# First input and first weights of two stages made in the stage before

## The chip, the cores and the metric

One core of a Trainium2 chip runs the whole kernel. The metric is the device time of one execution in microseconds, the median of several runs. All arithmetic results are float32; large products are made of three matmuls each ("split" products, below).

## What is computed

Two transformer layers on x of 16 sequences of 256 rows of 512 columns, each layer an attention and a dense part. In short:

```python
# layer 0: gamma, scale and shift come from silu(cond) @ Wada.T + bada
x = x + attn(ln(x) * (scale1 + 1) + shift1) * gamma1        # 16 heads of 32, normalised q and k
h = gelu_tanh((ln(x) * (scale2 + 1) + shift2) @ Wfc1.T + bfc1)   # 2048 hidden columns
x = x + (h @ Wfc2.T + bfc2) * gamma2
# layer 1: w * (1 + cond @ tw.T) scales the root-mean-square norm
h = ada_rms(x, cond, ln1_w, ln1_tw)
q, k, v = h @ Wq.T, h @ Wk.T, h @ Wv.T                       # 8 heads of 64, one k and v; rotary positions
x = x + softmax(rope(q) @ rope(k).T / 8) @ v @ Wo.T
h = ada_rms(x, cond, ln2_w, ln2_tw)
x = x + (silu(h @ Wg.T) * (h @ Wu.T)) @ Wd.T
```

## The kernel before

Four stages run one after the other: attention_l0 (names a0 or a_), mlp_l0 (m0 or m_, "the dense layer"), attention_l1 (a1 or a_) and mlp_l1. The attentions work on one sequence of 256 rows at a time (16 batches), the dense layer on 512 rows (8 blocks). Between stages x goes through DRAM.

Each stage has its own SBUF and PSUM tensors, semaphores and a program for each engine. `semaphores` (L43 to L54) clears a stage's semaphores and lets all engines wait for each other at its end; SP reaches that point only when the stage's last stores have landed. So no instruction of a stage starts before the last store of the one before.

The order on each engine is written by hand: `body(b)` lists one iteration's work for one engine, and `over_batches` calls it for each b, one or two iterations beyond both ends. Work of neighbouring batches is mixed in one iteration: while batch b has its softmax, b+1 and b+2 get their projections and norms, and b-1 its output. Iterations 14 to 16 of attention_l0 thin out (no batch is left to start); iteration 16 is called the drain. In the drain the conditioning matrices of the later stages are made as well: `section_product` and `section_fold` on PE, with `take_rows` and `by_feature` on DVE between them, for eight sections, of which 3 to 7 lie in the drain, their loads at iteration 15.

A split product multiplies high parts and low parts: weights and inputs are split by ACT (`round` L123, a copy to the reduced format, "high") and DVE (`rest` L128, the difference, "low"), and `split_products` (L97 to L99) makes three matmuls. The 2048 x 512 weights of the dense layer come in 16 pieces of 256 to 768 KB, in an order by their first use.

The dense layer's front for one block is: load x (`load_front`, L1276), statistics (L1438), root on POOL (L1323), normalise (L1451), transposes on PE (L1397), modulate and high on ACT (L1360, L1366), low on DVE (L1456). For block 0 all that stands at the head of the stage. A block then has 16 steps; step s holds up product s and down product s-3, 12 matmuls each; the up products alternate between two PSUM banks, which the activation on ACT (L1351) empties. At the end DVE adds the bias (L1466), POOL multiplies by gamma and adds the residual (L1328, L1331), and SP stores (L1291) and loads the next residual (L1286, two buffers for four tiles). The second attention has the same kind of front (L1610, L1957 to L1971, L1824, L1708, L1714, L1976) and projects with weights in four pieces (a_qkv) and two (a_out). The first attention ends in the projection (L99), a bias on DVE (L1031), two operations on POOL (L414, L417) and the store (L316).

## Time and profile before

| What | us |
|---|---|
| median of 3 runs | 3126.01 (3123.32 to 3126.7) |
| profiled execution, its own time | 3125.0 |
| its span, first to last instruction | 3122.8 |
| PE busy | 2970.6 |
| mean granted TensorE clock, share of full | 0.979 |

The profile is of one execution. A row of its timeline gives the start and length in us, the engine, the line, the operation with what it writes and reads, and in brackets how long the engine was idle before and what ended that. SPq and ACTq are DMA issues; xN at the end joins N equal instructions. Times within the span can be compared across engines.

### The profile page before, as it was taken

The numbers are of one execution on the slowest core, as the hardware profiler recorded it, in microseconds if no ns is written. First come the engines' busy times: TensorE is split into PE (matmuls) and PEld (weight loads), VectorE is DVE, ScalarE is ACT, GpSimd is POOL, SyncE is SP. The second block draws the span as 40 slices with busy tenths as digits, with TensorE's granted clock in tenths as the row PEclk, the third lists the DMA queues.
The fourth block names the chain that finished last, engine by engine and source line by source line (L and its number), as shares of the span: only waits on it lengthen the run. The fifth ranks groups of instructions, "written<-read, shape, count | busy, mean of one in ns | idle before, by whom it ended". The sixth has DMA issues, their size and how long they took to land. (4 is left out here: it accounts for less than half of the span.)

```text
span 3122.8 us, 45398 instructions
## 1 busy us (share of the span) xinstructions
PE 2970.6 (95%) x16020; PEld 2351.4 (75%) x16020; DVE 1342.9 (43%) x3634; ACT 1312.1 (42%) x3273; POOL 883.9 (28%) x744
## 2 busy tenths in 40 slices
PE   6899999996999999999599999699999999999999
PEld 4677777764787777787477777488887888888887
DVE  5777777764322222221366665343233332222222
ACT  4777777774322323222266666432222232111111
POOL 3788888872011111011255555200000000000000
PEclk9999999998999999999799999899999999999999
DMA  3011111125011110011211111411111141111111
GB/s 138 28 45 49 49 49 49 48 84 195 1 48 48 48 48 15 33 48 34 88 44 47 64 61 57 156 41 68 55 54 54 55 152 51 68 41 41 41 41 41
DMA packets 90847, 185.39 MB, mean 59 GB/s; under 512 B 10304, under 2 KB 12992, under 8 KB 88192
## 3 DMA queue, kind: packets, MB, share of 16 engines
q1 hardware_dynamic: 80544, 159.16, 14.9%
q10 hardware_dynamic: 10080, 23.34, 2.1%
q8 instruction: 130, 2.13, 0.3%
q14 instruction: 93, 0.76, 0.1%
HBM read 131.01 MB, written 51.45 MB: 58 GB/s over the span
## 5 line engine op out<-in xcount | busy, mean ns | idle before, releaser
L97 PE MATMUL m_psU<-m_hh,m_up_high 128*128 128x512 f32 x1024 | 409.7, 400 | 4.3 <-DVE m_hl L1456 4.3
L97 PE MATMUL m_psD<-m_down_high,m_uh 128*128 128x512 f32 x1024 | 405.6, 396 | 0.0
L98 PE MATMUL m_psU<-m_hl,m_up_high 128*128 128x512 f32 x1024 | 405.5, 396 | 0.0
L99 PE MATMUL m_psD<-m_down_high,m_ul 128*128 128x512 f32 x1024 | 405.4, 396 | 0.0
L99 PE MATMUL m_psU<-m_hh,m_up_low 128*128 128x512 f32 x1024 | 405.0, 396 | 0.0
L98 PE MATMUL m_psD<-m_down_low,m_uh 128*128 128x512 f32 x1024 | 405.0, 396 | 0.0
L2422 DVE TENSOR_TENSOR m_u<-m_psU,m_gate 128x512 f32<-128x512 f32 x128 | 88.6, 692 | 633.7 <-PE m_psU L99 633.6
L1351 ACT ACTIVATE m_act<-m_psU,m_b 128x512 f32<-128x512 f32 x128 | 88.0, 688 | 470.1 <-PE m_psU L99 470.0
L1460 DVE TENSOR_TENSOR m_ul<-m_act,m_uh 128x512 fp32r<-128x512 f32 x128 | 100.3, 784 | 381.0 <-ACT m_uh L1354 380.8
L510 ACT ACTIVATE a_prob<-a_prob,a_nmax 128x256 f32<-128x256 f32 x512 | 253.2, 498 | 25.9 <-DVE a_nmax L998 25.9
L408 POOL TENSOR_TENSOR a_prob<-a_prob,a_rd 128x512 f32<-128x512 f32 x208 | 232.9, 1138 | 107.4 <-DVE a_rd L1008 106.4
L2282 ACT ACTIVATE m_gate<-m_psG 128x512 f32<-128x512 f32 x128 | 76.6, 599 | 437.1 <-PE m_psG L99 437.1
L97 PE MATMUL a_psF<-a_qkv_high,a_hh 128*128 128x512 f32 (+1 forms) x640 | 244.9, 383 | 11.7 <-DVE a_qkv_low L128 6.5
L2287 ACT ACTIVATE m_uh<-m_u 128x512 fp32r<-128x512 f32 x128 | 81.0, 633 | 384.4 <-DVE m_u L2422 384.4
L97 PEld LDWEIGHTS m_psU<-m_hh,m_up_high 128*128 128x128 f32 x1024 | 192.7, 188 | 55.7 <-DVE m_hl L1456 10.3
L99 PE MATMUL a_psF<-a_qkv_high,a_hl 128*128 128x512 f32 (+1 forms) x640 | 231.9, 362 | 0.0
L98 PE MATMUL a_psF<-a_qkv_low,a_hh 128*128 128x512 f32 (+1 forms) x640 | 231.7, 362 | 0.0
L99 PEld LDWEIGHTS m_psU<-m_hh,m_up_low 128*128 128x128 f32 x1024 | 192.8, 188 | 47.1
L99 PEld LDWEIGHTS m_psD<-m_down_high,m_ul 128*128 128x128 f32 x1024 | 192.5, 188 | 47.1
L98 PEld LDWEIGHTS m_psD<-m_down_low,m_uh 128*128 128x128 f32 x1024 | 192.5, 188 | 46.3
L97 PEld LDWEIGHTS m_psD<-m_down_high,m_uh 128*128 128x128 f32 x1024 | 192.3, 188 | 46.5
L98 PEld LDWEIGHTS m_psU<-m_hl,m_up_high 128*128 128x128 f32 x1024 | 192.8, 188 | 45.0
(191 smaller groups left out, 5843.1 us busy)
## 6 DMA issues: line engine op xcount, KB each, us to landing
a_xin<-x SPq DMA_DIRECT2D x32, 512.0 KB, 4.6
a_xres<-x SPq DMA_DIRECT2D x64, 256.0 KB, 4.2
x<-a_y SPq DMA_DIRECT2D x64, 256.0 KB, 2.0
m_xin<-x SPq DMA_DIRECT2D x64, 256.0 KB, 5.0
m_xres<-x SPq DMA_DIRECT2D x64, 256.0 KB, 5.3
x<-m_y SPq DMA_DIRECT2D x64, 256.0 KB, 2.0
hidden<-m_h SPq DMA_DIRECT2D x8, 1024.0 KB, 5.0
x3h<-m_y SPq DMA_DIRECT2D x32, 256.0 KB, 2.2
```

The costliest lines, as they stand in the source:

```text
L97: eng.matmul(out, stat[0], mov[0], start=first, stop=False)
L98: eng.matmul(out, stat[0], mov[1], start=False, stop=False)
L99: return eng.matmul(out, stat[1], mov[0], start=False, stop=last)
L408: pool.tensor_tensor(p, p, rd[:, h % NP, :].unsqueeze(2).to_broadcast([P, TB, L]), ALU.mult)\
L510: ins = act.activation(prob[:, h % NP, qc, :], prob[:, h % NP, qc, :], ACT.Exp, scale=-1.0, bias=nmax[:, h % NP, qc:qc + 1], accum_out=den ...
L1351: act.activation(act32[:, j % 2, :], psU[j % 2][:, :], ACT.Gelu_apprx_tanh, bias=b1[:, j:j + 1]).then_inc(act_ready, 1)
L1460: dve.tensor_tensor(ul[:, j % 4, :], act32[:, j % 2, :], uh[:, j % 4, :].bitcast(F32), ALU.subtract).then_inc(ul_ready, 1)
L2282: act.activation(gate[:, j % 2, :], psG[:, :], ACT.Silu).then_inc(gate_ready, 1)
L2287: act.activation(uh[:, j % 4, :], u32[:, j % 2, :], ACT.Copy).then_inc(uh_ready, 1)
L2422: dve.tensor_tensor(u32[:, j % 2, :], psU[:, :], gate[:, j % 2, :], ALU.mult).then_inc(u32_ready, 1)
```

## The change

Two new classes, `DenseInput` and `AttentionInput`, hold the tensors, semaphores and steps of a stage's front, and are handed to the stage before. The tensors of a0 are put in another order in SBUF, so that the dense layer's input and its up weights lie where a0's tensors are dead by then.

```diff
+        if b.value() == B - 2:                    # a0, SP
+            for t in range(dense.TT):
+                dense.load(sp, scratch["x1"], At(0, 0), t)
         if b.value() == B - 1:
             sp.wait_ge(v_ready, B * TB)
-            for i in range(EARLY, NM):
-                load_section(i)
+            load_section(3)
+            load_section(4)
+            for n in range(3):
+                dense.weights.load(sp, n)
...
+        if b.value() == B - 2:                    # a0, POOL, after even(b, 6)
+            dense.roots(pool, At(0, 0))
...
+        if b.value() == B:                        # a0, ACT, after output_high(b - 1, 3)
+            act.wait_ge(feat_ready, 5)
+            for c in range(CC):
+                dense.modulate(act, section_bank(2 + c % 2), At(0, 0), c)
+                dense.high(act, At(0, 0), c)
+            for n in range(3):
+                dense.weights.round(act, n)
...
+        if i > EARLY:                             # a0, PE, section_product
+            pe.wait_ge(row_ready, i)
...
         if b.value() == B:                        # a0, PE, ahead of values(b - 1, 3)
+            dense.transposes(pe, section_bank(2), ident, At(0, 0), 0)
+            dense.transposes(pe, section_bank(3), ident, At(0, 0), 1)
...
+        if b.value() == B - 2:                    # a0, DVE, after score_max(b, 7)
+            dense.statistics(dve, At(0, 0), 0)
+            dense.statistics(dve, At(0, 0), 1)
...
+        if b.value() == B - 2:                    # a0, DVE, after score_max(b, 11)
+            for t in range(dense.TT):
+                dense.normalise(dve, At(0, 0), t)
...
-        for t in range(TT):                       # m0, SP
-            load_front(At(0, 0), t)
+        for n in range(EARLY, len(weights.order)):
+            weights.load(sp, n)
...
+    def load_next():                              # m0, SP, at the end of block 7's body
+        for n in range(TAKEN):
+            attend.weights.load(sp, n)
+    def load_next_input():                        # m0, SP, at b = 8, ahead of back(7, t)
+        sp.wait_ge(up_ready, NB * NJ)
+        for i in range(2):
+            attend.load(sp, scratch["x2"], At(0, i))
...
+        if b.value() == NB and s < TB:            # m0, POOL
+            attend.root(pool, At(0, 0), s)
...
-                for t in range(TT):
+                for t in range(TT if b.value() < NB else TB):
                     residual(b - 1, t)
...
+        if b.value() == NB and s == OUT_AT - 1:   # m0, PE; ACT has modulate and high there
+            pe.wait_ge(act_ready, NB * NJ)
+            for pair in range(2):
+                attend.transposes(pe, psU[pair], ident, At(0, 0), pair)
...
+    def last_residual(t):                         # m0, DVE, after attend.low
+        dve.wait_ge(y_bias, done)
+        dve.tensor_tensor(y[:, t, :], y[:, t, :], gamma[:, t // TB, :], ALU.mult).then_inc(last_gamma, 1)
+        dve.wait_ge(res_loaded[t % 2], 32 * (NB - 1) + 16 * (t // 2 + 1))
+        dve.tensor_tensor(y[:, t, :], y[:, t, :], xres[:, t % 2, :], ALU.add).then_inc(last_ready, 1)
```

Further: products 3 and fold 3 move from the drain to the end of iteration 15; two folds get other banks, and each product of the drain waits for the take of the one before it; the second half of the m transposes (c = 2, 3) stands after the projection of the first 128 rows. In m0 the four a_qkv pieces are rounded and their rests made in block 7, steps 6 to 9, and DVE has the statistics and normalise of the next stage's first two tiles at step 0 of b = 8, after the last low part of the activations. The a1 stage starts at the projections of batch 0; only the two a_out pieces are still loaded and split in it, beside the first projections.

How the order changes on DVE at the end of the first attention: a0_y is the bias add of the last batch's output (PSUM bank psF2 for its first 128 rows, psF0 for the second), a0_rows the take of a section's product. Before:

```order
L892 SCALAR_TENSOR_TENSOR mod0_1<-a0_psS2,a0_bada_feat 128x16x4
L875 COPY a0_rows<-a0_psS0 128x512
L892 SCALAR_TENSOR_TENSOR mod0_1<-a0_psS3,a0_bada_feat 128x16x4
L1031 TENSOR_TENSOR a0_y<-a0_psF2,a0_pbias 128x512
L885 TENSOR_TENSOR a0_gam<-a0_psS1,a0_bada 16x512
L875 COPY a0_rows<-a0_psS2 128x512
L1031 TENSOR_TENSOR a0_y<-a0_psF0,a0_pbias 128x512
L888 SCALAR_TENSOR_TENSOR mod1_0<-a0_psS0,a0_lnw 128x64
```

Now (m0_hl are the low parts of the dense layer's first input, m0_up_low the rests of its first weights):

```order
L1101 COPY a0_rows<-a0_psS0 128x512
L1257 TENSOR_TENSOR a0_y<-a0_psF2,a0_pbias 128x512
L248 TENSOR_TENSOR m0_hl_53<-m0_h32_51,m0_hh_52 128x512 x2
L1114 SCALAR_TENSOR_TENSOR mod1_0<-a0_psS1,a0_lnw 128x64
L1101 COPY a0_rows<-a0_psS0 128x512
L1257 TENSOR_TENSOR a0_y<-a0_psF0,a0_pbias 128x512
L128 TENSOR_TENSOR m0_up_low_55<-m0_up_raw_56,m0_up_high_54 128x512
L1114 SCALAR_TENSOR_TENSOR mod1_1<-a0_psS1,a0_lnw 128x64
L128 TENSOR_TENSOR m0_up_low_55<-m0_up_raw_56,m0_up_high_54 128x512
L128 TENSOR_TENSOR m0_up_low_55<-m0_up_raw_56,m0_up_high_54 128x1024
```

The last bias add stood ahead of the last take and now stands behind it, and behind two more low parts; three rests follow it.

On DVE at the end of the dense layer (m0_y from psD is the bias of a tile, a1 the next attention; the two branches are the border of the stages). Before:

```order
L1466 TENSOR_TENSOR m0_y<-m0_psD0,m0_b2 128x512
L1466 TENSOR_TENSOR m0_y<-m0_psD1,m0_b2 128x512
L1466 TENSOR_TENSOR m0_y<-m0_psD2,m0_b2 128x512
L1466 TENSOR_TENSOR m0_y<-m0_psD3,m0_b2 128x512
L1270 UNCONDITIONAL_BRANCH
L1949 UNCONDITIONAL_BRANCH
L1957 BN_STATS a1_stats<-a1_xin 128x6
```

Now:

```order
L313 TENSOR_SCALAR a1_xn_12703<-a1_xin_12702,a1_rstd 128x512 x2
L1693 TENSOR_TENSOR m0_y<-m0_psD0,m0_b2 128x512
L1693 TENSOR_TENSOR m0_y<-m0_psD1,m0_b2 128x512
L1693 TENSOR_TENSOR m0_y<-m0_psD2,m0_b2 128x512
L1693 TENSOR_TENSOR m0_y<-m0_psD3,m0_b2 128x512
L339 TENSOR_TENSOR a1_hl_12706<-a1_h32_12704,a1_hh_12705 128x512 x2
L1700 TENSOR_TENSOR m0_y<-m0_y,m0_gamma 128x512
L1703 TENSOR_TENSOR m0_y<-m0_y,m0_xres 128x512
L1700 TENSOR_TENSOR m0_y<-m0_y,m0_gamma 128x512
L1703 TENSOR_TENSOR m0_y<-m0_y,m0_xres 128x512
L1504 UNCONDITIONAL_BRANCH
```

The next stage's normalise stands ahead of the last biases, its low parts behind them, and two residuals (a multiplication and an addition each) come from POOL to DVE, ahead of the border.

On SP at the border of attention and dense layer, from the last stores on. Before:

```order
L316 DMA x1<-a0_y 128x512 x2
L328 DMA gamma<-a0_gam 16x512
L294 UNCONDITIONAL_BRANCH
L1271 UNCONDITIONAL_BRANCH
L1276 DMA m0_xin<-x1 128x512 x4
L1297 DMA m0_b1<-bfc1F 128x16
L1297 DMA m0_b2<-bfc2 128x512
L1297 DMA m0_ident<-ident 128x128
```

Now:

```order
L507 DMA x1<-a0_y 128x512 x2
L519 DMA gamma<-a0_gam 16x512
L485 UNCONDITIONAL_BRANCH
L1505 UNCONDITIONAL_BRANCH
L118 DMA m0_down_raw_12709<-Wfc2T 128x512 x2
L118 DMA m0_up_raw_56<-Wfc1T 128x1024
L118 DMA m0_down_raw_12709<-Wfc2T 128x1024
L118 DMA m0_up_raw_56<-Wfc1T 128x1024
L118 DMA m0_down_raw_12709<-Wfc2T 128x1024
```

The loads of the first input are gone from the head of the stage, and the loads of the weights, which ACT issued before, stand there, 13 in all.

## Rows read from the trace of the kernel before

**Rows 1.** The page, busy us, share of the span and instructions by engine.
```profile
PE 2970.6 (95%) x16020; PEld 2351.4 (75%) x16020; DVE 1342.9 (43%) x3634; ACT 1312.1 (42%) x3273; POOL 883.9 (28%) x744
```
**Rows 2.** Windows: start:end, length; PE, PEld, DVE, ACT, POOL busy; PEclk, DMA share, GB/s.
```profile
742.00:765.00 23.00, 3.85 (x17) 2.99 (x17) 7.24 (x21) 5.27 (x10) 1.12 (x2) 0.56 0.84 301
765.00:769.00 4.00, 4.00 (x12) 3.04 (x12) 2.24 (x4) 3.94 (x8) 0.00 (x0) 0.54 1.03 410
769.00:790.00 21.00, 21.00 (x91) 16.71 (x91) 20.08 (x22) 20.07 (x24) 0.00 (x0) 1.00 0.44 172
1504.70:1537.10 32.40, 1.94 (x8) 1.57 (x8) 12.38 (x25) 7.78 (x12) 11.20 (x11) 0.57 0.50 176
2022.20:2028.20 6.00, 5.98 (x14) 4.72 (x15) 1.77 (x3) 1.00 (x2) 0.00 (x0) 0.50 0.94 335
```
**Rows 3.** Timeline, first transition: start, us, engine, line, operation, idle before and its releaser.
```profile
738.43 0.69 DVE L1031 TENSOR_TENSOR a_y<-a_psF,a_pbias 128x512 f32<-128x512 f32 x1 [2.24 <-PE a_psF L99]
...
740.26 0.69 DVE L875 COPY a_rows<-a_psS 128x512 f32<-128x512 f32 x1 [0.80 <-PE a_psS L647]
...
741.92 0.33 SPq L316 DMA_DIRECT2D x<-a_y  x1
...
745.66 1.76 SPq L1276 DMA_DIRECT2D m_xin<-x  x4
...
749.07 0.69 DVE L1438 BATCH_NORM_STATS2 m_stats<-m_xin 128x6 f32<-128x512 f32 x1 [6.74 <-DMA m_xin<-x]
...
756.83 1.92 DVE L1451 TENSOR_SCALAR m_xn<-m_xin,m_mv,m_rstd 128x512 f32<-128x512 f32 x4 [1.20 <-POOL m_rstd L1323]
...
759.69 1.97 PE L1397 MATMUL m_psT<-m_ident,m_xn 128*128 128x128 f32 x8 [17.62 <-DMA m_ident<-ident]
...
765.07 0.78 PE L97 MATMUL m_psU<-m_hh,m_up_high 128*128 128x512 f32 x1
```
**Rows 4.** Timeline, second transition, from the last dense biases to the first projection.
```profile
1504.77 2.48 DVE L1466 TENSOR_TENSOR m_y<-m_psD,m_b 128x512 f32<-128x512 f32 x4 [9.23 <-PE m_psD L99]
...
1511.29 0.43 SPq L1286 DMA_DIRECT2D m_xres<-x  x1
...
1514.89 1.26 POOL L1331 TENSOR_TENSOR m_y<-m_y,m_xres 128x512 f32<-128x512 f32 x1
...
1519.37 0.34 SPq L1606 DMA_DIRECT2D a_ident<-ident  x1
...
1530.72 1.94 PE L1824 MATMUL a_psF<-a_ident,a_xn 128*128 128x128 f32 x8 [26.05 <-DVE a_xn L1971]
...
1537.13 0.60 PE L97 MATMUL a_psF<-a_qkv_high,a_hh 128*128 128x320 f32 x1 [4.47 <-DVE a_hl L1976]
```
**Rows 5.** Timeline, iteration 14 of the first attention, DVE and PE.
```profile
654.51 0.42 DVE L1023 TENSOR_TENSOR a_oTl<-a_psF,a_oTh 128x256 fp32r<-128x256 f32 x1 [1.85 <-ACT a_oTh L523]
...
667.19 0.18 DVE L1008 RECIPROCAL a_rd<-a_den 128x4 f32<-128x4 f32 x1 [0.33 <-issue]
...
670.05 1.22 DVE L972 TENSOR_REDUCE a_ss<-a_square 128x32 f32<-128x1024 f32 x1 [0.69 <-ACT a_square L498]
...
672.19 1.07 PE L738 MATMUL a_psF<-a_pT,a_v 128*32 128x256 f32 x16 [0.45 <-DVE a_v L966]
```
**Rows 6.** Timeline, iteration 13, DVE and POOL side by side.
```profile
641.86 1.53 DVE L951 TENSOR_TENSOR a_hl<-a_h,a_hh 128x512 fp32r<-128x512 f32 x1
...
642.80 1.72 POOL L414 TENSOR_TENSOR a_y<-a_y,a_gamma 128x512 f32<-128x512 f32 x1
```
**Rows 7.** ACT's timeline in the first dense block, then DMA: KB each, us to landing.
```profile
767.96 1.14 ACT L123 ACTIVATE m_down_high<-m_down_raw 128x512 fp32r<-128x512 f32 x2
...
769.00 1.04 ACT L123 ACTIVATE m_up_high<-m_up_raw 128x1024 fp32r<-128x1024 f32 x1
...
771.36 0.69 ACT L1351 ACTIVATE m_act<-m_psU,m_b 128x512 f32<-128x512 f32 x1
...
m_up_raw<-Wfc1T ACTq DMA_DIRECT2D x4, 512.0 KB, 11.3
```

More of the change, by code:

```diff
@@ L1307, in body @@
                     for t in range(TT):
-                        if (b + 1).live(NB) and not (b + 1).first():
-                            load_front(b + 1, t)
-                over_blocks(body)
+                        if (b + 1).live(NB):
+                            dense.load(sp, scratch["x1"], b + 1, t)
+                    if b.value() == NB - 1:
+                        load_next()
+                over_blocks(body, 0)
                 for t in range(TT):
@@ L1483, in body @@
                                 add_bias(b - 1, t)
+                        if b.value() == NB and s == OUT_AT:
+                            for pair in range(2):
+                                attend.low(dve, At(0, 0), pair)
+                            for t in range(TB, TT):
+                                last_residual(t)
                         bb, j = chunk(b, s, ACT_LAG)
@@ L1489, in body, with attention_l1 @@
                                 weights.rest(dve, n)
-                        if not (b + 1).first():
-                            pieces(b + 1, s, statistics, STATS_AT)
-                            pieces(b + 1, s, normalise, NORM_AT)
-                        if s == NJ - 1 and (b + 1).live(NB) and not (b + 1).first():
+                        if b.value() == NB - 1 and s in NEXT_AT:
+                            attend.weights.rest(dve, NEXT_AT[s])
+                        if b.value() == NB and s == 0:
+                            for t in range(TB):
+                                attend.root_mean_square(dve, At(0, 0), t)
+                            for t in range(TB):
+                                attend.normalise(dve, At(0, 0), t)
+                        pieces(b + 1, s, statistics, STATS_AT)
+                        pieces(b + 1, s, normalise, NORM_AT)
+                        if s == NJ - 1 and (b + 1).live(NB):
                             for c in range(CC):
                                 low_h(b + 1, c)
-                over_blocks(body)
-def attention_l1(nc, io, scratch, mods):
+                over_blocks(body, 0)
+def attention_l1(nc, io, scratch, mods, attend, sem):
     with ExitStack() as ctx:
@@ L1598, in wait_bank @@
                     return
-        order = [("qkv", 0, 2), ("qkv", 2, 4), ("qkv", 4, 6), ("qkv", 6, 8), ("out", 0, 2), ("out", 2, 4)]
-        weights = ChunkWeights(sem, "w", tiles, {"qkv": io["Wqkv1T"], "out": io["WoT"]}, order)
+        AHEAD = 4
         with nc.Block() as block:
@@ L1635, in body @@
                         store(b - 1, 1)
-                over_batches(body)
+                load_rope(At(0, 0))
+                load_rope(At(0, 1))
+                for n in range(AHEAD, len(weights.order)):
+                    weights.load(sp, n)
+                over_batches(body, first=0)
                 for t in range(TB):
@@ L1754, in output_high @@
                     act.activation(oTh[:, b.par, g, :], bank_of(f"o{g}")[:, 0:L], ACT.Copy).then_inc(oTh_ready, 1)
-                for n in range(len(order)):
-                    weights.round(act, n)
                 def body(b):
@@ L1784, in body @@
                         take_qb(b + 1, 1)
+                    if (b + 1).first():
+                        for n in range(AHEAD, len(weights.order)):
+                            weights.round(act, n)
                     if back:
@@ L2018, in residual @@
                     dve.tensor_tensor(y[:, t, :], bank_of(f"out{t}")[:, :], xres[:, t, :], ALU.add).then_inc(y_ready, 1)
-                for t in range(TB):
-                    root_mean_square(At(0, 0), t)
-                    normalise(At(0, 0), t)
-                for n in range(len(order)):
-                    weights.rest(dve, n)
                 def body(b):
@@ L2030, in body @@
                     ahead = (b + 2).live()
-                    later = ahead and not (b + 2).first()
+                    later = ahead
                     if back:
@@ L2065, in body @@
                         by_angles(b + 1, 1)
+                    if (b + 1).first():
+                        for n in range(AHEAD, len(weights.order)):
+                            weights.rest(dve, n)
                     if now:
```

502 lines of the change are left out of this document (305 added, 197 removed).

## Prediction

> **What bounds the kernel now.** I read the page's busy table first: TensorE (PE) is busy 2970.6 us of a span of 3122.8 us [rows 1], so what does not close a hole in PE's row is worth nothing. Second comes the table of busy time by window [rows 2]: inside a stage PE is full (21.00 us of 21.00 at granted clock 1.00), between stages nearly empty: 3.85 us of 23.00 from 742 to 765 (first attention to dense layer) and 1.94 of 32.40 from 1504.7 to 1537.1 (dense layer to second attention). These two holes are what the change works on; call them T1 and T2. The third view is the timeline across T1 [rows 3]. The drain ends in a chain of waits: the last projection's bias on VectorE (DVE) at 738.43, two operations of GpSimd (POOL), the store at 741.92, and only then the next stage, whose first instructions start at 745.66. Then a second chain runs in series: four loads, statistics from 749.07, the root, normalise at 756.83, and transposes at 759.69, which in the end wait for the last small load (the identity). The first up product starts at 765.07, 19.4 us after the stage opened. T2 has the same form [rows 4]: last biases at 1504.77, four residuals on POOL until 1516.15, last store, stage open at 1519.37, transposes at 1530.72, first projection at 1537.13, 17.8 us after the stage opened.
>
> **The change, T1: what goes.** The chain from 745.66 to 765.07 leaves the new stage. Its steps are still done, but among the last attention iterations. If all inputs are there when the stage opens, PE starts about 0.2 us after it, so 19.2 us go, less what the moved work does to the drain.
>
> Iteration 14 pays first [rows 5]. DVE gets four statistics (0.69 and an aggregate each, some 0.93 us with the pause between them, an estimate from the start of 749.07 [rows 3]) and a variance: 3.9 us. Two fall into an idle stretch of 1.85 us before 654.51; the others I let end where DVE idles again. The four normalise operations (1.92 us [rows 3]) stand in front of the reciprocal of 667.19 and shift it by 1.7 us. The idle 0.69 us before 670.05 absorbs a part, so the value bias comes 1.0 us later, and the product of 672.19 waited for exactly that (0.45 us). I carry 1.0 us (0 if later waits absorb it, 2 if the root on POOL comes late).
>
> The drain itself: PE gets 16 transposes (1.97 for eight [rows 3]), all between products that wait for DVE or ACT; I cost them at nothing, and at 3.9 us if that cover is gone. The last projection ends 1.0 us later, by the shift above. But the last bias add now stands on DVE behind the last take of rows, which ends a serial chain of product, take and fold; that take started at 740.26 [rows 3], and with the shift and a shorter chain ahead of it I put its end at 741.65. The add then starts at 741.65, not at 738.43: 3.2 us later (1.0 if it is not held by the take at all, 5 if the chain is slower).
>
> Behind the add POOL does its two operations and DVE now has three rests of weights (0.69 for 512 columns, like any subtract of that width). The trace shows what this does [rows 6]: DVE's subtract of 641.86, same width, took 1.53 us, until after POOL's operation in front of 642.80 had ended; POOL's next took 1.72, against 1.26 for such an operation [rows 4]. The same pair stands in 13 iterations. Two inputs in SBUF on DVE and an operation of POOL keep each other out. So each of POOL's two operations waits for a rest, 0.6 us: 1.2 us. The Trainium skill (SBUF — State Buffer, Who interferes with whom) says that a VectorE instruction with two SBUF inputs and a GpSimd instruction that reads SBUF contend, and that whoever is first holds the port for its whole length; by that rule, the trace agrees, the change's own DVE work lies against the chain that opens the stage, and without it the sum would be 1.2 us better.
>
> The store so comes 3.2 + 1.2 = 4.4 us later and the stage opens at 745.66 + 4.4 = 750.1; first up product 750.3 instead of 765.07: 14.8 us.
>
> **T1: what is late next.** Before, all 16 weight loads were issued when the stage opened and had 19 us of lead. Now three pieces are in SBUF, enough for four up steps, and 13 pieces (7 MB) are issued by SyncE (SP) when the stage opens. With the queues full (410 GB/s [rows 2]) 1 MB takes 2.6 us; with 2 us ahead of the first byte, an estimate, pieces 3 to 5 have landed 5 us after the opening. ScalarE (ACT) rounds them (1.14 for two and 1.04), loads its table and does the first activation (to 772.05 from 770.04, 2.0 us [rows 7]): the last ends 8.1 us after the opening, some of it overlapped. PE wants the first product's PSUM bank for the third up step at 0.2 + 7.3 = 7.5 us, and the fourth waits a little again. Stall 1.5 us (0 to 5: 512 KB pieces issued behind others took 11.3 us to land [rows 7]).
>
> Clock: PE ran at 0.54 in the first 4 us [rows 2]. At the low level a product takes 6.00/14 = 0.43 us, at full clock 21.00/91 = 0.23 [rows 2]; 4 us cost 1.7 us. That stays, and since PE now starts straight into products I add 0.6 us: the restart at 2022 was low for 6.00 us [rows 2], which would be 0.9 more; as now, nothing. T1: 14.8 - 1.5 - 0.6 = **12.7 us** (8 to 17).
>
> **T2.** The loads of the first two tiles are issued when the last up product is done, four down steps (48 products, 11.2 us) before 1504.7, so at 1493.5. From the opening to the transposes the same chain took 11.35 us (1530.72 - 1519.37); that puts it at 1504.8, just at the end of the products, and from there to the first projection it took 6.4 us, so modulation and subtracts end at about 1511. The stage opens 8 us later, so none of it is on PE's path. What sets the opening is the tail of the residuals [rows 4]. Two of the four go to DVE. Before, POOL's last ended at 1516.15 and the stage opened 3.2 us later. Now POOL does two, until about 1510.9 alone; DVE's two subtracts and a multiplication fall beside them and by the exclusion of [rows 6] cost 0.45 each: 1512.2. Only then is the buffer of the last tile's residual free; its load (issued at 1511.29 before, at 1512.6 now) needs some 3 us, at most the 3.6 after which POOL used it at 1514.89. With 0.69 us for the addition on DVE the last store is at 1516.3, the opening at 1519.4. So the residuals on DVE gain nothing (1.5 us either way). What goes is the chain in the stage: first projection at 1519.6 instead of 1537.13: 17.5, less 0.6 for the colder start. T2: **16.9 us** (14.5 to 19).
>
> The weights of the second attention are loaded and split in the last dense block; DVE and ACT are busy 43% and 42% of the whole span [rows 1] and less in that block, so this is hidden. The out weights are rounded in the new stage, where PE needs them only a batch later. The queue that issues the dense weights changes from ACT to SP; each issue costs the same there, and what waits behind it, the next block's input, is not due until late in that block, 92 us long ((1504.7 - 765)/8).
>
> **Sum.** 12.7 + 16.9 = 29.6. The profiled execution took 3125.0 us, 1.0 under the median of 3126.0, so 3126.0 - 29.6 = 3096.4, say **3096 us**.
>
> **Rivals.**
> A. The first dense block starves, since 7 MB start with the stage and not 19 us ahead. For it: the DMA engines were 0.84 busy all through the hole from 742 to 765 [rows 2], which PE no longer waits out. Against: four up steps need nothing of it. Stall 6 to 9 us instead of 1.5: 3102.
> B. The drain becomes longer than 4.4 us, because DVE executes its list in order and all that stands in front of the last bias add waits in turn for ACT, PE or POOL. For it: the gaps in that chain (2.24 and 0.80 us [rows 3]) are waits between engines. A drain of 8 to 10 us: 3101.
> C. More is won: no collision at the end of the drain (1.2), the last residual early on DVE (1.5), and the clock does not fall in the shorter holes (2 x 1.7): 3090.
> D. Slower: after a restart PE stays at the low level through the first block, since its work comes in pieces with waits. A product then costs 0.20 us more; the 29.6 us are eaten after 148 products (12 up steps), and at 200 the kernel would be at 3136. Against: the restart at 765 was at 1.00 from 769 on [rows 2].
> E. The early work does not come early, since it waits for its loads, and both stages open as now: 3126.
>
> **How the numbers follow.** Forecast 0.55 (3091 to 3101), A 0.13, B 0.14, C 0.13, D 0.02, E 0.03. The range 3087 to 3106 holds A, B and C and most of the bounds: 0.85. A measurement of this kernel tells about 0.2%, 6 us, from no change. Faster by more than that 0.95, within it 0.03, slower 0.02.
>
> **What would show it.** The first up product within 0.5 us of the stage's opening, at about 750; POOL's last two operations longer than 1.27; a wait of PE at the third up step of 0.5 to 2 us (A: over 4, released by a rest of weights); the last bias add at about 741.7; from the last down product to the first projection 15 us instead of 32.4; two residuals on DVE after their loads. It is wrong if the stage opens later than 753 (B), if PE stands more than 5 us in the first block (A), or if the clock is under 1.00 for more than 6 us after a restart (D).

## The result, and the profile after

The changed kernel takes **3076.84 us** (median of 4 runs, 3074.38 to 3077.81) against 3125.03 us of the kernel before in the same comparison: a ratio of 0.9845, 95% interval 0.9833 to 0.9856. The direction was forecast, the size was not: 3096 with a range of 3087 to 3106 stood on record. The profiled execution took 3077.8 us with a span of 3075.6, which is 47.2 us shorter than the span of before.

The busy table of the page, which answers [rows 1] (engine, busy us, share of the span, instructions), already shows that the holes are not the whole story:

```profile
PE 2948.8 (96%) x16020; PEld 2347.9 (76%) x16020; DVE 1355.8 (44%) x3638; ACT 1311.0 (43%) x3273; POOL 883.0 (29%) x740
```

PE executes the same 16020 instructions and is busy 21.8 us less than in [rows 1]. Closing a hole takes idle time away. It cannot make the busy time smaller, unless PE's clock or the time of an instruction has changed.

The way to find out is to cut the span at events that both traces have, and to take the difference piece by piece:

| piece of the span | before, us | after, us | difference | forecast |
|---|---|---|---|---|
| start to the last projection product of the first attention | 738.01 | 742.21 | +4.2 | +1.0 |
| from there to the first up product (T1) | 27.06 | 10.89 | -16.2 | -15.8 |
| first dense block, beyond a later block of the same kernel | 1.90 | 5.56 | +3.7 | +2.1 |
| the dense layer otherwise, 3072 products | 737.3 | 718.2 | **-19.1** | **0** |
| last down product to first projection (T2) | 32.85 | 14.80 | -18.1 | -17.5 |
| second attention, second dense layer, end | 1585.7 | 1584.0 | -1.7 | +0.6 |
| sum | 3122.8 | 3075.6 | -47.2 | -29.6 |

Each number is a difference of two starts in the timeline (the blocks of the dense layer: 384 products each; one of the later blocks takes 92.53 us before and 90.20 after). Five of the six pieces add up to -28.1 where -29.6 was forecast. The sixth, in which the forecast saw nothing, is the miss.

T1 in the timeline of the changed kernel, which answers [rows 3] (start, us, engine, line, operation, idle time before and its releaser):

```profile
742.21 0.39 PE L99 MATMUL a_psF<-a_proj_high,a_oTl 128*128 128x512 f32 x1
...
744.46 0.69 DVE L1101 COPY a_rows<-a_psS 128x512 f32<-128x512 f32 x1 [0.80 <-PE a_psS L866]
...
745.07 0.68 DVE L1257 TENSOR_TENSOR a_y<-a_psF,a_pbias 128x512 f32<-128x512 f32 x1
...
745.83 1.64 POOL L622 TENSOR_TENSOR a_y<-a_y,a_gamma 128x512 f32<-128x512 f32 x1 [1.39 <-DVE a_y L1257]
...
746.45 3.77 DVE L128 TENSOR_TENSOR m_up_low<-m_up_raw,m_up_high 128x512 fp32r<-128x512 f32 x2
747.61 1.52 POOL L625 TENSOR_TENSOR a_y<-a_y,a_xres 128x512 f32<-128x512 f32 x1
...
752.91 0.10 POOL L1578 MEMSET a_minus_half<- 128x1 f32 x1 [3.77 <-POOLq L54]
...
753.10 0.77 PE L97 MATMUL m_psU<-m_hh,m_up_high 128*128 128x512 f32 x1 [6.83 <-PEq L54]
...
760.33 1.06 ACT L123 ACTIVATE m_up_high<-m_up_raw 128x1024 fp32r<-128x1024 f32 x1 [3.35 <-DMA m_up_raw<-Wfc1T]
761.40 1.28 ACT L1599 ACT_TABLE_LOAD   x1
762.70 0.69 ACT L1599 ACTIVATE m_act<-m_psU,m_b 128x512 f32<-128x512 f32 x1
763.53 0.47 PE L97 MATMUL m_psU<-m_hh,m_up_high 128*128 128x512 f32 x1 [1.89 <-ACT m_act L1599]
```

The order of events is the forecast one: the last bias add behind the take of rows, GpSimd's two operations beside VectorE's subtracts (1.64 and 1.52 us), the stage's opening, and a product 0.2 us after it. The chain of loads, statistics, normalise and transposes that took 19.4 us is gone. In the first block PE waits 1.89 us for the first activation: the weight piece that ScalarE rounds ahead of it in its list has arrived at 760.33, 7.4 us after the opening; then come the table load and the activation.

T2, which answers [rows 4]:

```profile
1470.07 0.69 DVE L296 BATCH_NORM_STATS2 a_stats<-a_xin 128x6 f32<-128x512 f32 x1 [1.61 <-DMA a_xin<-x]
...
1476.84 0.39 PE L99 MATMUL m_psD<-m_down_high,m_ul 128*128 128x512 f32 x1
1477.07 1.03 PE L320 MATMUL m_psU<-m_ident,a_xn 128*128 128x128 f32 x8
...
1484.56 0.43 SPq L1515 DMA_DIRECT2D m_xres<-x  x1
...
1487.36 0.69 DVE L1703 TENSOR_TENSOR m_y<-m_y,m_xres 128x512 f32<-128x512 f32 x1 [1.25 <-DMA m_xres<-x]
...
1491.45 0.33 SPq L1832 DMA_DIRECT2D a_ident<-ident  x1
...
1491.64 0.60 PE L97 MATMUL a_psF<-a_qkv_high,a_hh 128*128 128x320 f32 x1 [13.54 <-PEq L54]
```

The transposes now follow the last down product directly. The last residual waits for its load (1.25 us), as forecast, the stage opens 14.6 us after the last down product, and the first projection follows 0.2 us later.

The windows that answer [rows 2] (start:end, length; busy time of PE, PEld, DVE, ACT and POOL; granted clock, DMA share, GB/s):

```profile
753.10:759.10 6.00, 6.00 (x14) 4.76 (x15) 1.32 (x2) 1.26 (x2) 0.00 (x0) 0.50 0.82 265
759.10:763.50 4.40, 2.54 (x11) 1.71 (x11) 1.22 (x1) 3.11 (x4) 0.00 (x0) 1.00 0.99 343
763.50:790.00 26.50, 26.34 (x115) 21.52 (x116) 21.58 (x30) 19.22 (x23) 0.72 (x1) 1.00 0.64 252
1491.60:1496.40 4.80, 4.76 (x18) 4.79 (x19) 2.85 (x11) 0.44 (x1) 1.27 (x2) 0.50 0.62 156
```

After both restarts the granted clock is 0.50 (1.2 GHz), for 6.0 and 4.8 us, and then 1.00 (2.4 GHz).

### Where the 19.1 us are: products that follow each other faster

The groups of instructions by line, with shapes kept apart, in the window from 1000 to 1200 us, in the middle of the dense layer (line, engine, operation, names, shape, count | busy us, mean ns of one | idle before). Before:

```profile
L97 PE MATMUL m_psD<-m_down_high,m_uh 128*128 128x512 f32 x138 | 54.7, 396 | 0.0
```

After:

```profile
L97 PE MATMUL m_psD<-m_down_high,m_uh 128*128 128x512 f32 x142 | 55.3, 389 | 0.0
```

The same product of the same shape takes 389 ns instead of 396 by the profile (matmuls overlap, so the length of one is longer than the distance of two). In the timeline, products in full groups of 12 start some 0.234 us apart before and 0.227 us apart after. A whole later block of 384 products goes from 92.53 to 90.20 us, 0.0061 us for one product, and 3072 times that is 18.7 us. The granted clock is 1.00 in both windows, and these products have no idle time before them. So neither clock nor waits explain it. In the second dense layer nothing changed: 0.233 us before and after.

The trace of before had the faster distance in it too, in the first attention (100 to 700 us):

```profile
L99 PE MATMUL a_psF<-a_qkv_high,a_hl 128*128 128x512 f32 x336 | 131.4, 391 | 0.0
...
L99 PE MATMUL a_psF<-a_proj_high,a_oTl 128*128 128x512 f32 x112 | 44.2, 395 | 0.0
```

391 ns for the first projections, where the output projections of the same stage have 395 and the dense layer 396, for the same shape. That could have been read before the prediction.

What did the change do to these products? It writes none of them differently. But the early tiles of the dense layer (input and first weights) must lie in memory that the attention does not use, so all its tiles got other addresses. By the start addresses in the built programs (bytes in each partition of SBUF, remainder by 256), the weights of the first dense layer start at 128 and its activations at 224 before; after the change both start at 160. In the second dense layer they lie 32 apart both times: a tile of 16 bytes stands between them and takes 32. In the first attention the operands of the first projections start equal, those of the output projections 128 apart, in both kernels.

### The profile page after: what moved, and what is told of

Its sections match the earlier page's. It is cut to its first block and busy times, and to the rows that moved or that the text cites. A ratio compares the mean times of both kernels' runs of the same rounds, so it can differ in the third digit from the quotient of the medians.

```text
span 3075.6 us, 45430 instructions
## 1 busy us (share of the span) xinstructions
PE 2948.8 (96%) x16020; PEld 2347.9 (76%) x16020; DVE 1355.8 (44%) x3638; ACT 1311.0 (43%) x3273; POOL 883.0 (29%) x740
```

## The experiments

### Is it the addresses?

The theory: what counts is how far the start of the weights and the start of the activations lie apart, by some power of two (one of the two is PE's stationary operand, the other the moving one). The rival: the addresses are an accident beside the cause, and the faster products come from the change's order, its queues or its clock. The first two runs add one unused tile of 32 bytes, and nothing else, to the kernel before (`b_pad_m0`) and to the second dense layer of the changed kernel (`a_pad_m1`). The distance then becomes a multiple of 64.

```
 minus_half = sb("minus_half", [P, TT])
+sb("pad", [P, 8])
 xn = sb("xn", [P, TT, C])
```

> The kernel before with 32 bytes of unused SBUF put in front of the dense layer's activations; nothing else. Theory P (phase): a product of 512 columns takes 0.227 us from start to start where the SBUF start addresses of its two operands agree modulo 64 bytes and 0.2335 where they differ by 32; before, the dense layer's weights stand at 0 and its activations at 32. P expects all 3072 dense products at 0.227 and the time 3072 x 0.0064 = 19.7 us lower, 3105. Theory Q (the cadence came with something else of the change: the tensors' order in SBUF, other traffic beside the products): 0.2335 as before, 3125.

Measured: 3122.01 us, ratio 0.9993 (0.9983 to 1.0003), products 0.232 us apart instead of 0.234; the dense layer gains 3.9 us, less than the runs scatter.

> The changed kernel with the same 32 bytes put in front of the last stage's activations, whose weights stand at 32 and activations at 0 modulo 64. P: the 4608 products of the last stage go from 0.2335 to 0.227, 29.5 us less, 3047. Q: no change, 3077.

Measured: 3063.84 us, ratio 0.9801 (0.9787 to 0.9816). The second dense layer takes 1081.1 us instead of 1092.6; its gate and up products are 0.230 and 0.229 us apart, its down products still 0.233.

So an unused tile changes the time, which speaks against the rival, but a multiple of 64 is not the rule: neither run gained half of what was expected. The first form of the theory falls.

The same tile in front of the first dense layer's `act32` in the changed kernel (`a_off_m0`) puts 32 bytes between the down weights and their activations and leaves the up products as they are:

> The changed kernel with 32 bytes between the dense layer's down weights and its hidden activations: the down products' operands now differ by 32 modulo 64, the up products' still agree. P: the 1536 down products go to 0.2335, up stay at 0.227; 9.8 us more, 3086.7. Q: no change, 3077.

Measured: 3087.27 us, ratio 0.9872 (0.9855 to 0.9889). Down products 0.233 us, up products 0.228. Half of the change's unforeseen gain is gone with 32 bytes (the row of the table above that had 718.2 us has 728.6 here), and no instruction has another place.

`a_fine` shifts the starts by 4 and 16 bytes, through tiles that are a little longer and are used from their second or fifth element on (two unused tiles in the second dense layer and the same edit of the low parts are left out here):

```
-uh = sb("uh", [P, 4, T], F32R)
+uh = sb("uh", [P, 4 * T + 16], F32R)[:, 4:4 + 4 * T].rearrange("p (j n) -> p j n", j=4)
...
-hh = sb("hh", [P, 2, CC, T], F32R)
+hh = sb("hh", [P, 2 * CC * T + 16], F32R)[:, 1:1 + 2 * CC * T].rearrange("p (i k n) -> p i k n", i=2, k=CC)
```

> The changed kernel with other offsets between the operands: 16 bytes for the dense down products, 4 bytes for the gate and up products of the last stage, 64 bytes for its down products. P in the form 'modulo 64': last stage's down products at 0.227 (9.8 us less). For 4 and 16 bytes P leaves open whether any difference costs or only one of 32: 0.227 if it is 32-byte lines that count, 0.2335 or more if it is any difference. Q: all as in the changed kernel (dense down 0.227, last stage 0.2335).

Measured: 3092.57 us, one run. Distances of 16 and 80 give 0.233 us in the first layer, and 64 gives 0.233 in the down products of the second, so the form "modulo 64" falls here too. The gate and up products of the second layer give 0.236 to 0.237, more than any other. Their distance is 4 by 64, as the expectation has it, but by 256 it is 132 for the high and 196 for the low parts of the activations; whether the 4 bytes or the rest makes them so slow is not shown.

Now the theory in its second form: the products are fast when the two starts agree by 512 bytes (or a part of that). `b_m0_512` is the kernel **before** with an unused tile of 416 bytes in its first dense layer:

```
 minus_half = sb("minus_half", [P, TT])
+sb("pad", [P, 104])
 xn = sb("xn", [P, TT, C])
```

> The kernel before with 416 unused bytes in front of the dense layer's activations, nothing else: the SBUF starts of both operands of each dense product then agree modulo 512 bytes. Theory P2 (what the first four runs leave of P): the cadence is 0.227 us where the starts agree modulo 512 (or a divisor of it above 128), and 0.229 to 0.236 elsewhere; 32 bytes of padding had left a difference of 128. P2 expects the 3072 dense products at 0.227 and 19.7 us less, 3105.5. Theory Q2 (the cadence also wants the order of tensors, or the other stage's code, of the changed kernel): 0.232 to 0.234, within 4 us of 3125.

Measured: 3105.2 us, ratio 0.9936 (0.9921 to 0.9951), products 0.227 us apart. In the window of the two lines above:

```profile
L97 PE MATMUL m_psD<-m_down_high,m_uh 128*128 128x512 f32 x143 | 55.6, 389 | 0.0
```

The kernel before, with no instruction moved, gains 19.1 us from one unused tile (3124.33 in the same comparison), and its dense layer takes the 718.2 us of the changed kernel.

`a_m1_512` is the changed kernel with an unused tile of 480 bytes at the same place of its second dense layer (`+sb("pad", [P, 120])`):

> The changed kernel with 480 unused bytes in front of the last stage's activations: the operands of its 4608 products agree modulo 512. P2: 0.2335 to 0.227, 29.5 us less than the changed kernel, 3047. Q2: as with a difference of 64 bytes at best, 3064, or unchanged, 3077.

Measured: **3046.74 us**, ratio 0.9758 (0.974 to 0.9776). The same groups by line in the second dense layer, 2600 to 2800 us; the changed kernel:

```profile
L97 PE MATMUL m_psU<-m_hh,m_up_high 128*128 128x512 f32 x96 | 37.9, 395 | 0.0
```

and with the unused tile:

```profile
L97 PE MATMUL m_psU<-m_hh,m_up_high 128*128 128x512 f32 x100 | 38.9, 389 | 0.0
```

The layer takes 1062.9 us instead of 1092.6: 29.7 us, 0.0064 for each of 4608 products.

`a_256` asks whether 512 or 256 is the period. By 512, it puts 256 bytes between the starts of the first layer's down products and of the second layer's gate and up products:

```
 act32 = sb("act32", [P, 2, T])
+sb("pad2", [P, 64])
 uh = sb("uh", [P, 4, T], F32R)
...
 minus_half = sb("minus_half", [P, TT])
+sb("pad", [P, 184])
 xn = sb("xn", [P, TT, C])
...
 u32 = sb("u32", [P, 2, T])
+sb("pad2", [P, 64])
 uh = sb("uh", [P, 4, T], F32R)
```

> The changed kernel with a difference of 256 bytes for the dense down products and for the last stage's gate and up products, and none (modulo 512) for its down products. P2 with modulus 256: all at 0.227. P2 with modulus 512: the last stage's down products at 0.227, the two kinds with 256 at 0.230 or more. Q2: nothing at 0.227 in the last stage.

Measured: 3049.25 us, one run; all products of both layers 0.227 us apart, the second layer 1063.0 us. 256 is enough. All runs together, the distance being the remainder by 256 of how far the two starts lie apart:

| distance, bytes | where | products apart, us |
|---|---|---|
| 0 | first layer after, `b_m0_512`, `a_m1_512`, `a_256` | 0.227 |
| 16 and 80 (high and low parts) | down of `a_fine`, first layer | 0.233 |
| 32 | second layer before and after; down of `a_off_m0` | 0.233 |
| 64 | `a_pad_m1`: gate, up, down | 0.230, 0.229, 0.233 |
| 64 | down of `a_fine`, second layer | 0.233 |
| 96 | first layer before | 0.234 |
| 128 | `b_pad_m0` | 0.232 |
| 132 and 196 (high and low parts) | gate and up of `a_fine` | 0.236 to 0.237 |

That equal starts make the products fast, whatever the order of the work, is shown in both directions and in both kernels. Why is not: no view of the profile reaches into the reads of the two operands. Nor is the distance the whole rule away from 0, since 64 gives three different values.

### T1: what opens the stage, and what the moved work costs PE

`a_drain1` takes the last bias add ahead of the take of rows and lets VectorE's subtracts for the weights wait until GpSimd has done its last operation:

```
 dense.low(dve, At(0, 0), 3)
+add_bias(b - 1, 1)
 by_feature(6)
 take_rows(7)
...
-dense.weights.rest(dve, 0)
 by_feature(7)
+dve.wait_ge(y_ready, B * TB)
+dense.weights.rest(dve, 0)
 dense.weights.rest(dve, 1)
```

> The changed kernel with two edits on VectorE in the drain: the last bias add stands ahead of the last feature and take, and the three rests of the up weights wait until GpSimd's last residual is done. In the changed kernel the last bias add ran at 745.07, GpSimd's last two operations took 1.64 and 1.52 and ended at 749.13, and the first up product came at 753.10. Theory D (order on VectorE plus exclusion with GpSimd hold the end of the drain): bias add at 743.3, GpSimd's two at 1.27 each from 744.4, end 747.0, first up product 2.1 us earlier, 751.0. Theory E (the end is held by TensorE, whose drain work grew, so that VectorE's order matters little): bias add and end move by less than 1 us, first up product after 752.

Measured: 3081.73 us, one run. Its timeline in T1:

```profile
743.56 0.40 PE L99 MATMUL a_psF<-a_proj_high,a_oTl 128*128 128x512 f32 x1
...
744.56 0.68 DVE L1257 TENSOR_TENSOR a_y<-a_psF,a_pbias 128x512 f32<-128x512 f32 x1
...
745.74 1.26 POOL L622 TENSOR_TENSOR a_y<-a_y,a_gamma 128x512 f32<-128x512 f32 x1
...
747.14 1.26 POOL L625 TENSOR_TENSOR a_y<-a_y,a_xres 128x512 f32<-128x512 f32 x1
...
752.39 0.77 PE L97 MATMUL m_psU<-m_hh,m_up_high 128*128 128x512 f32 x1 [4.76 <-PEq L54]
```

The add follows the last projection product after 1.00 us instead of 2.86, GpSimd's two operations take 1.26 us each instead of 1.64 and 1.52, and the first up product comes 8.83 us after the projection instead of 10.89. So the late add and the collision cost 2.06 us together, of which the collision is 0.64 (1.64 + 1.52 - 2 x 1.26). Theory D holds. The first block gives 1.0 of the 2.06 back: PE waits 2.62 us there for the activation, not 1.89, and behind that wait the granted clock is 0.50 for another 3.4 us. That the total is 3.9 us above the changed kernel's profiled run has nothing to do with it: the attention ahead of it ended 1.35 us later and the second attention, which is the same code, took 2.7 us longer.

The Trainium skill (SBUF — State Buffer, Who interferes with whom) says that a VectorE instruction with two SBUF inputs contends with a GpSimd instruction that reads SBUF, over a port pair that one of them holds; the trace agrees, with 0.26 to 0.38 us for each of the two operations that met a subtract, and none where the subtracts wait.

`a_drain2` adds an order on PE: the values of the last heads stand ahead of the dense layer's first eight transposes, and the last eight behind the second output projection; the last two chunks of its input and the weights' subtracts come after GpSimd's last operation. The expectation says that all transposes stand behind both projections. In the edit the first eight still stand ahead of both.

```
-dense.transposes(pe, section_bank(2), ident, At(0, 0), 0)
-dense.transposes(pe, section_bank(3), ident, At(0, 0), 1)
 values(b - 1, 3)
+dense.transposes(pe, section_bank(2), ident, At(0, 0), 0)
+dense.transposes(pe, section_bank(3), ident, At(0, 0), 1)
...
 project_out(b - 1, 0)
-dense.transposes(pe, section_bank(2), ident, At(0, 0), 2)
-dense.transposes(pe, section_bank(3), ident, At(0, 0), 3)
...
 project_out(b - 1, 1)
+dense.transposes(pe, section_bank(2), ident, At(0, 0), 2)
+dense.transposes(pe, section_bank(3), ident, At(0, 0), 3)
```

> The changed kernel with the drain put in another order: TensorE first does what ends the attention (the values of the last heads, both output projections) and only then the dense layer's transposes; on VectorE the last bias add stands ahead of the section's last feature and row step, and the work for the dense layer's pieces waits until GpSimd has done its last product of the attention. The yardstick is the time from the start of the last transposes of probabilities (the four ahead of the first dense transposes on TensorE) to the first up product, which leaves out how the attention before it happened to run: 27.8 us in the changed kernel, 25.8 us in the run a_drain1, which has the VectorE part of this edit alone. Theory (the drain's TensorE queue is not covered: its transposes and row products delay the last output projection by 2.9 us): the second output projection ends 2 to 3 us sooner in that yardstick, and the first up product follows after 22.9 to 23.8 us. Rival (TensorE's extra work is hidden, and what opens the stage is GpSimd's or the store's own chain): the yardstick stays at 25.8 within 0.5 us. In both the first block may give up to 2 us back, since its later pieces do not come sooner; the time is 3074 to 3080 us.

There is a slip in this expectation: the 27.8 and 25.8 us are counted from a group of transposes two groups earlier than the one that the text names. From the named one it is 23.88 us in the changed kernel, 21.84 in `a_drain1`, and 23.21 here. Measured: 3073.86 us, one run, and neither side's number came: the yardstick grew by 1.4 us over `a_drain1`. From the named transposes to the last output projection product it takes 12.95 us here and 12.99 in the changed kernel.

```profile
728.17 0.66 PE L946 MATMUL a_psF<-a_ident,a_prob 128*128 128x128 f32 x4
...
729.85 1.07 PE L957 MATMUL a_psF<-a_pT,a_v 128*32 128x256 f32 x16 [1.02 <-DVE a_pT L1244]
730.85 1.09 PE L231 MATMUL a_psS<-a_ident,m_xn 128*128 128x128 f32 x8
...
733.66 0.50 PE L97 MATMUL a_psF<-a_proj_high,a_oTh 128*128 128x512 f32 x1
...
744.06 1.26 POOL L625 TENSOR_TENSOR a_y<-a_y,a_xres 128x512 f32<-128x512 f32 x1
...
747.44 2.42 DVE L128 TENSOR_TENSOR m_up_low<-m_up_raw,m_up_high 128x512 fp32r<-128x512 f32 x3
...
751.38 0.77 PE L97 MATMUL m_psU<-m_hh,m_up_high 128*128 128x512 f32 x1 [5.32 <-PEq L54]
```

Two effects cancel here. With the first eight transposes out of the way the values simply wait for VectorE instead (1.02 us): in the changed kernel these transposes lay beside that wait and cost nothing, as the prediction had it. In their new place they take time ahead of the first projection (3.82 us from the values to it, 2.99 in the changed kernel), and the last eight, gone from between the projections, give as much back (2.14 us from one projection to the other, not 3.02). So the last eight do cost 0.9 us in the changed kernel, in a stretch in which PE has no wait at all. Two rows of the changed kernel there, and the window of its PE from the values to the last projection (start:end, length; busy time; granted clock, DMA share, GB/s):

```profile
730.90 1.07 PE L957 MATMUL a_psF<-a_pT,a_v 128*32 128x256 f32 x16
...
736.77 1.04 PE L231 MATMUL a_psS<-a_ident,m_xn 128*128 128x128 f32 x8
...
730.90:742.20 11.30, 11.30 (x73) 1.00 0.25 73
```

The stretch is hardly longer than in the kernel before (11.31 us, 11.25 there), because a section's fold of about the same length that stood between the two projections there has another place now. A drain with all sixteen transposes behind both projections was not run. The stage opened later than in `a_drain1`, because now VectorE is the last: GpSimd was done at 745.32, VectorE at 749.86, and the stage opened at 751.2. In the three kernels the opening comes 3.8 us after GpSimd's end (the store lies in between) or 1.3 us after VectorE's, whichever is later.

### T2: the residuals on VectorE

`a_poolres` gives the last two residuals back to GpSimd and keeps all else:

```
-for t in range(TT if b.value() < NB else TB):
+for t in range(TT):
     residual(b - 1, t)
...
-for t in range(TB, TT):
-    last_residual(t)
```

> The changed kernel with the dense layer's last four gamma products and residual adds all on GpSimd again, as they are before the change; the early pieces of the second attention stay. The yardstick is the time from the first transposes of the second attention's input (right behind the last down product) to its first projection: 14.6 us in the changed kernel. Prediction's step (moving two of the four to VectorE gains nothing, since the last input load of the residual is what they wait for): 14.6 us within 0.7. Rival (GpSimd's own chain is the bound when it holds all four, 1.2 to 1.3 us an operation with two more pairs): 15.8 to 17.5 us. The time is 3074 to 3080 us in the first case, 1 to 3 us more in the second.

Measured: 3076.14 us, one run. Its timeline:

```profile
1474.21 0.39 PE L99 MATMUL m_psD<-m_down_high,m_ul 128*128 128x512 f32 x1
...
1485.54 1.26 POOL L1573 TENSOR_TENSOR m_y<-m_y,m_xres 128x512 f32<-128x512 f32 x1
...
1490.21 0.33 SPq L1827 DMA_DIRECT2D a_ident<-ident  x1
...
1490.39 0.60 PE L97 MATMUL a_psF<-a_qkv_high,a_hh 128*128 128x320 f32 x1 [14.91 <-PEq L54]
```

From the transposes (1474.44) to the first projection it takes 15.95 us against 14.57: the rival. GpSimd does not wait for the load any more; its own eight operations end 12.6 us after the last down product, where VectorE's share lets them end after 11.2. The move to VectorE gains 1.4 us; the prediction gave it nothing. (In the kernel before, without the next stage's pieces on VectorE beside them, the eight ended after 11.9 us.)

### The savings together

`a_best` is `a_drain2` with the 480 bytes of `a_m1_512`. In `a_best2`, ScalarE also rounds the three early weight pieces before the last two chunks of the input, and VectorE subtracts two of them between the last two bias adds:

```
+dense.weights.rest(dve, 0)
+dense.weights.rest(dve, 1)
 add_bias(b - 1, 1)
...
 dense.low(dve, At(0, 0), 3)
-dense.weights.rest(dve, 0)
-dense.weights.rest(dve, 1)
 dense.weights.rest(dve, 2)
```

> The drain of a_drain2 and, in the second dense layer, the 480 bytes of a_m1_512 together. Theory (the two savings are independent: the yardstick of the drain stays at 23.2 us against 27.8, of which the first block gives back about 1 us, and products of the second dense layer follow at 0.227 us): 3043 us, between 3041 and 3045, so 0.973 to 0.9745 of the kernel before. Rival (the drain's gain is given back in full by the first block's wait for the activation): 3046 to 3048 us.

Measured: 3045.7 us, ratio 0.975 (0.9736 to 0.9765), between the ranges of the two. The 27.8 carries the slip named above.

> As a_best, and in the drain ScalarE rounds the three early weight pieces before it takes the last two chunks of the dense layer's input, so that VectorE subtracts two of them between the two last bias adds and has one fewer pair behind GpSimd's last product. Theory (in a_drain2 VectorE's last subtraction, which ended 1.3 us before the stage opened, opens it): the yardstick falls from 23.2 by 0.8 to 1.5 us, although GpSimd's products take up to 0.4 us longer each beside the two subtractions; 3042 us. Rival (the last store, or GpSimd's products beside VectorE's, open the stage): the yardstick stays at 23.2 or grows by up to 0.8 us; 3043 to 3044 us.

Measured: **3044.29 us**, ratio 0.9739 (0.9723 to 0.9754). In the trace the steps are there: 23.22 us from the named transposes to the first up product in `a_best`, 22.0 in `a_best2`, a gain of 1.2 inside the expected 0.8 to 1.5, though the 3042 us did not come. VectorE's last subtract and the first product:

```profile
749.27 1.22 DVE L128 TENSOR_TENSOR m_up_low<-m_up_raw,m_up_high 128x1024 fp32r<-128x1024 f32 x1
...
752.01 0.76 PE L97 MATMUL m_psU<-m_hh,m_up_high 128*128 128x512 f32 x1 [4.12 <-PEq L54]
```

As times of the whole kernel these two and `a_m1_512` (3046.74) cannot be told apart: their intervals overlap. What both kernels owe is the 480 bytes. `a_best2` has the lowest median of all kernels here, 2.6% under the kernel before.

## Why the prediction was wrong, point by point

**The step that failed** is the premise "what does not close a hole in PE's row is worth nothing", and with it the sum, "12.7 + 16.9 = 29.6". It adds up what becomes of the holes and takes every product between them at the duration of before, a term put at nothing without a reason. The dense layer's products gave 19.1 us, because the change moved their tiles. None of the five rivals held this. C ("more is won") looked for more in the holes too. The forecast of 3096 less 19.1 is 3077, the measured time, but part of that agreement is luck, since some terms were off in opposite directions.

**Iteration 14**, forecast +1.0: the product that stood at 672.19 in [rows 5] came 0.9 us later against what stands ahead of it, and its wait grew from 0.45 to 1.22. In the other runs of the changed order the shift is 0.9 to 1.5. Right. Its row in the timeline after:

```profile
673.59 1.07 PE L957 MATMUL a_psF<-a_pT,a_v 128*32 128x256 f32 x16 [1.22 <-DVE a_v L1192]
```

**The drain on PE**: its dense transposes were forecast at nothing, since they stand between products that wait. From the last heads' values to the last projection the sum came out (11.31 us, 11.25 before), but the reason holds for the first eight alone; the last eight take 0.9 us without a wait beside them, and a fold of that length had left the place. Not forecast was another 0.9 us between the values of the last two groups of heads (7.47 us instead of 6.57). It is there in every run of the changed order, where the section's products stand in other places on PE; that these are its cause was read from the traces alone and not tried.

**The rest of the +4.2 us** at the last projection is not the change. 0.5 us is there from the first 100 us on, and 1.8 come in iteration 15, where the granted clock fell to 0.50 once more. Windows of PE alone (start:end, length; busy time; granted clock, DMA share, GB/s); before:

```profile
699.80:702.30 2.50, 2.50 (x37) 1.00 1.01 420
```

after:

```profile
701.30:705.00 3.70, 3.70 (x34) 0.57 1.07 410
```

and the same work in the changed order again, in `a_256`:

```profile
697.90:700.40 2.50, 2.50 (x37) 1.00 1.04 396
```

The windows ahead of the first two are alike: PE busy 4.96 of 6.8 us at 0.70 before, 5.15 of 7.3 at 0.73 after. The order of before lost the same 1.8 us in iteration 15 in the runs `b_pad_m0` and `b_m0_512`, and the changed order gained 1.3 there in `a_256` and `a_fine`, all against the profiled run of before. One profile of each kernel can't be compared to better than this.

**The opening**, "4.4 us later, first up product 750.3": from the last projection to the first up product 11.3 us were forecast and 10.89 came, the same within 0.02 us in seven runs of this order. Inside it, the add came when the take of rows was done, as forecast; the collision was 0.64 us where 1.2 stood, since the two operations were held up by 0.38 and 0.26 us and not by 0.6 each. The stage opened at 752.91, close to the 753 of rival B, but through what came ahead of the last projection.

**The first dense block**, forecast 2.1 us (stall 1.5, colder clock 0.6): 3.7. The stall was 1.9 at the third up step, where it was forecast, but its size is partly luck: the piece came 7.4 us after the opening, not 5, and PE was at the third step after 8.7 us, not 7.5. The low clock lasted 6.0 us where it lasted 3.6 before, some 1.1 us more by the products' distances of 0.43 and 0.23; what is left, some 0.7 us, is spread over the first four steps. It is a loose term: `a_best` paid 4.05 us, where the piece that ScalarE waits for came 6.0 us after the opening and not 7.4. `a_poolres` paid 7.86: PE waited 3.27 us for the activation, and then the clock fell a second time:

```profile
757.70:764.50 6.80, 6.17 (x15) 0.50 1.02 421
```

So it did in `a_drain1` and `a_drain2`, which waited 2.62 and 2.82 us and paid 6.6 and 6.5. Rival A (a stall of 6 to 9 us) did not happen in the changed kernel.

**T2**, forecast 17.5 less 0.6: 18.1, and the colder start is lost in the second attention's own spread (481 to 491 us between runs). The sum was right, one step in it was wrong: the two residuals on VectorE did gain 1.4 us.

**D and E** did not happen in the changed kernel: the clock was at 1.00 from 759.1 on, 6.0 us after the restart, which is just the bound that was set for D, and both stages started with their inputs there.

## What to carry to other kernels

A change that adds or moves a tile moves every tile behind it, so compare the start addresses of both operands of the matmuls that fill the time; where products of one shape follow each other at two distances in the same trace at the same clock, try first to give the stationary and the moving operand equal starts by 256 bytes (one unused tile here, worth 0.6% of the kernel in the first dense layer and 1.0% in the second). For a change that closes holes, cut both traces at common events and compare the busy time too: a PE that is less busy with the same instructions is a second effect, with a price of its own.

## What was not expected of the hardware

- The distance of two products depends on where their two operands start: 0.227 us with equal starts by 256 bytes, 0.229 to 0.237 otherwise, at a granted clock of 1.00. The cause inside the chip stays open.
- Stretches of the attention with many short waits differ between runs of the same code, by 3 us in iteration 15 and by 10 in the whole second attention (481 to 491 us): the granted clock of the same work in iteration 15 was 0.57 in one run and 1.00 in another. The dense layer's later blocks, where PE is always busy, repeat within 0.05 us in 90.2.
